# Every second step's products of one-hots and weights on GpSimd instead of VectorE, in a product-key layer

### Which function is being tuned?

```python
    x_norm = x * inv * norm_w
    q = (x_norm @ wq).reshape(B, T, HEADS, 2, DIM_KEY)
    sim = jnp.einsum('bthpd,hkpd->pbthk', q, keys)
    s1, i1 = jax.lax.top_k(sim[0], K)
    s2, i2 = jax.lax.top_k(sim[1], K)
    all_idx = (i1[..., :, None] * NUM_KEYS + i2[..., None, :]).reshape(B, T, HEADS, K * K)
    all_scores = (s1[..., :, None] + s2[..., None, :]).reshape(B, T, HEADS, K * K)
    final_scores, pk = jax.lax.top_k(all_scores, K)
    final_idx = jnp.take_along_axis(all_idx, pk, axis=-1)
    wd = expert_down[final_idx]
    wu = expert_up[final_idx]
    hidden = jnp.einsum('btd,bthkd->bthk', x_norm, wd)
    hidden = jax.nn.gelu(hidden, approximate=False)
    hidden = hidden * jax.nn.relu(final_scores)
    out = jnp.einsum('bthk,bthkd->btd', hidden, wu)
```

### What was edited?

`hw` of every odd step is made by GpSimd, which begins when `hi` of the step is ready; VectorE goes on with `lo`. TensorE waits for both. Even steps are as before. The semaphores `hi_made`, `lo_made` and `hot_odd` are new.

```diff
@@ -1591,7 +1591,11 @@
 
     def spread(i, k):
         n, step = k % 2, NS * i + k
-        e.wait_ge(s["hot_ready"], step + 1)
+        if n:
+            e.wait_ge(s["lo_made"], step // 2 + 1)
+            e.wait_ge(s["hot_odd"], step // 2 + 1)
+        else:
+            e.wait_ge(s["hot_ready"], step // 2 + 1)
         if step > 1:
             e.wait_ge(s["weighed_hid"], step - 1)
         for t in range(SUB):
@@ -1666,12 +1670,17 @@
             e.wait_ge(s["n_turned"], NT)
         elif step > 1:
             e.wait_ge(s["g_done"], step - 1)
-        e.tensor_tensor(m.hi[n], m.iotax[:, 0:NC, :], one(m.turn[i % 2][:, 0, cols], NC), ALU.is_equal).then_inc(*own.up())
-        e.tensor_tensor(m.lo[n], m.iotax, one(m.turn[i % 2][:, 1, cols], P), ALU.is_equal)
-        e.wait_ge(own.sem, own.n)
-        e.tensor_tensor(m.hw[n], bcast(m.hi[n], "p (o a) t -> p o a t", [P, 3, NC, SUB], o=1),
-                        bcast(m.wpart[i % 2][:, :, cols], "p m (o t) -> p m o t", [P, 3, NC, SUB], o=1), ALU.mult
-                        ).then_inc(s["hot_ready"], 1)
+        q = e.tensor_tensor(m.hi[n], m.iotax[:, 0:NC, :], one(m.turn[i % 2][:, 0, cols], NC), ALU.is_equal)
+        if n:
+            q.then_inc(s["hi_made"], 1)
+            e.tensor_tensor(m.lo[n], m.iotax, one(m.turn[i % 2][:, 1, cols], P), ALU.is_equal).then_inc(s["lo_made"], 1)
+        else:
+            q.then_inc(*own.up())
+            e.tensor_tensor(m.lo[n], m.iotax, one(m.turn[i % 2][:, 1, cols], P), ALU.is_equal)
+            e.wait_ge(own.sem, own.n)
+            e.tensor_tensor(m.hw[n], bcast(m.hi[n], "p (o a) t -> p o a t", [P, 3, NC, SUB], o=1),
+                            bcast(m.wpart[i % 2][:, :, cols], "p m (o t) -> p m o t", [P, 3, NC, SUB], o=1), ALU.mult
+                            ).then_inc(s["hot_ready"], 1)
 
     def weigh(i, k):
         t0 = (i % 2) * P + k * SUB
@@ -1717,6 +1726,18 @@
     e.wait_ge(s["ld_store"], 16 * NT)
 
 
+def keyed_pool(e, m, s):
+
+    for step in range(1, NS * NT, 2):
+        i, cols = step // NS, slice(step % NS * SUB, (step % NS + 1) * SUB)
+        e.wait_ge(s["hi_made"], step // 2 + 1)
+        if step > 1:
+            e.wait_ge(s["g_done"], step - 1)
+        e.tensor_tensor(m.hw[1], bcast(m.hi[1], "p (o a) t -> p o a t", [P, 3, NC, SUB], o=1),
+                        bcast(m.wpart[i % 2][:, :, cols], "p m (o t) -> p m o t", [P, 3, NC, SUB], o=1), ALU.mult
+                        ).then_inc(s["hot_odd"], 1)
+
+
 
 
 
@@ -1733,6 +1754,7 @@
             experts1_pool(e, m, s)
             mix_pool(e, m, s, m.mixb2, 1)
             iotax_pool(e, m, s)
+            keyed_pool(e, m, s)
 
         def sp_program(e):
             attention_sp(e, m, s, io)
```

More of the change, by code:

```diff
@@ L244 @@
 wkey_done wkey_copied scaled_n n_turned xn_ready
-sims_done sims_copied sims_taken packs_ready packs_turned w_copied turn_copied rest_taken kept hot_ready g_done weighed_hid
+sims_done sims_copied sims_taken packs_ready packs_turned w_copied turn_copied rest_taken kept hi_made lo_made hot_odd hot_ready g_done weighed_hid
 hid_done gelu_done out0_done out1_done out_added ld_store
```

### What did one profiled run look like?

One profiled execution on the slowest core, in us unless ns is written; L12 is line 12 of the kernel. 1 busy time (PEld: TensorE's weight loads), 2 busy tenths in 40 slices (PEclk: granted clock), 3 DMA queues, 4 the chain that ended last, 5 costly groups with the idle time before them and its releaser, 6 DMA issues.

```text
span 2194.2 us, 35767 instructions
## 1 busy us (share of the span) xinstructions
PE 1911.8 (87%) x12508; PEld 1443.0 (66%) x12508; DVE 1337.9 (61%) x5345; ACT 451.1 (21%) x1512; POOL 142.8 (7%) x166
## 2 busy tenths in 40 slices
PE   7868599999649999992699798997998989979899
PEld 3435366666545555561588686786786877868688
DVE  6983422222253333336968859779688697795992
ACT  5872133333221222212301001001010010000100
POOL 0000111111221111104000000000000000000000
PEclk9995699999858999996768759668586696775868
DMA  8000511212281111125100000000000000000000
GB/s 266 11 2 29 180 33 31 73 35 68 86 291 35 33 35 33 33 73 170 58 2 1 6 1 1 6 1 6 2 1 6 1 1 6 1 6 1 1 6 6
DMA packets 57747, 89.69 MB, mean 41 GB/s; under 512 B 6501, under 2 KB 42213, under 8 KB 57190
## 3 DMA queue, kind: packets, MB, share of 16 engines
q1 hardware_dynamic: 50758, 68.80, 9.3%
q0 software_dynamic: 6816, 18.62, 3.0%
HBM read 70.88 MB, written 16.52 MB: 40 GB/s over the span
## 4 chain that ended last, share of the span: by engine, by line
PE 57%; DVE 30%; issue 2%; DMA 1%; POOL 1%; ACT 1%; DVEq 0%; POOLq 0%; ACTq 0%
PE banks L1599 16%; PE banks L1145 9%; PE banks L891 7%; PE banks L873 6%; PE banks L1399 5%; PE banks L1560 4%; DVE hs L1437 3%; DVE hs L1424 3%; PE banks L1183 3%; DVE ht L1427 2%; DVE hs L1419 2%; DVE hs L1432 2%; DVE ybias L1480 2%; DVE weights L1476 2%; DVE ybias L1486 2%
## 5 line engine op out<-in xcount | busy, mean ns | idle before, releaser
L1599 PEld LDWEIGHTS banks<-att 128*128 128x128 bf16 x6144 | 424.4, 154 | 68.6 <-issue 39.4
L1599 PE MATMUL banks<-att 128*128 128x32 bf16 x6144 | 427.1, 251 | 21.8 <-DVE att L1672 21.8
L1560 PE MATMUL banks<-weights 128*128 128x256 f32 x1024 | 311.1, 452 | 0.0
L1560 PEld LDWEIGHTS banks<-weights 128*128 128x128 f32 x1024 | 227.3, 228 | 35.0
L1580 PE MATMUL banks<-weights 128*128 128x256 f32 x1024 | 245.9, 386 | 0.8 <-ACT weights L1319 0.8
L1680 DVE TENSOR_TENSOR weights<-weights,banks 128x512 f32<-128x512 f32 x128 | 87.9, 687 | 224.7 <-PE banks L1599 224.6
L1580 PEld LDWEIGHTS banks<-weights 128*128 128x128 f32 x1024 | 200.6, 196 | 30.6 <-issue 1.2
L1635 ACT ACTIVATE weights<-banks 128x512 f32<-128x512 f32 x128 | 76.4, 597 | 533.1 <-PE banks L1580 533.1
L1670 DVE TENSOR_TENSOR att<-weights,xg 128x2048 bf16<-128x2048 bf16 x128 | 155.9, 1218 | 0.0
L891 PE MATMUL banks<-weights,tokens 128*128 x312 | 145.8, 611 | 0.7 <-DVE tokens L916 0.7
L873 PE MATMUL banks<-weights,ht 128*128 x624 | 142.9, 382 | 2.6 <-ACT ht L957 2.6
(11 more groups left out here) (249 smaller groups left out, 2429.6 us busy)
## 6 DMA issues: line engine op xcount, KB each, us to landing
rows_out<-ys SPq DMA_DIRECT2D x78, 128.0 KB, 1.7
weights<-in_w1T SPq DMA_DIRECT2D x8, 1024.0 KB, 13.6
weights<-in_w2T SPq DMA_DIRECT2D x8, 1024.0 KB, 12.6
weights<-in_W SPq DMA_DIRECT2D x16, 512.0 KB
weights<-in_W SPq DMA_DIRECT2D x8, 1024.0 KB
weights<-in_downT SPq DMA_DIRECT2D x4, 1024.0 KB, 5.2
weights<-in_up SPq DMA_DIRECT2D x4, 1024.0 KB, 5.9
weights<-in_xT SPq DMA_DIRECT2D x4, 512.0 KB, 5.5
```

The costliest lines, as they stand in the source:

```text
L1560: x = e.matmul(banks[:, B_OUT + n, 0:D], m.hid[:, c, n * P:(n + 1) * P], m.up[:, c, :], start=(c == 0), stop=(c == NC - 1))
L1599: x = e.matmul(banks[:, B_G + n, t * NC:(t + 1) * NC], m.lo[n][:, :, t], m.hw[n][:, part, :, t], start=(part == 0), stop=(part == 2))
```

### How fast was the old version?

| | |
|---|---|
| median of 3 runs | 2195.51 us (2190.45 to 2200.77) |
| profiled execution | 2195.46 us, span 2194.2 us |
| PE busy | 1911.8 us (87%) |
| DVE busy | 1337.9 us (61%) |
| POOL busy | 142.8 us (7%), none of it after the experts but one iota |
| chain that ended last | PE 57%, DVE 30% |
| L1669 `hi`, L1670 `lo`, L1672 `hw` on DVE | mean 418, 1218, 951 ns |
| L1680 `weigh` on DVE | mean 687 ns; idle before it 224.7 us, 224.6 of them ended by PE L1599 |

### Faster or slower?

Run time went up by 1.1%.

The changed kernel takes 2220.48 us (median of 4 runs, 2217.26 to 2224.86), the kernel before 2196.37 us beside it: a ratio of 1.0113, with a 95% interval of 1.0080 to 1.0146. It is slower by 24.1 us.

The account below looks back on a forecast made before the run. It took TensorE to set the pace. Late steps cost 10 us over eight groups plus three of some 1 us, 13 us; waiting behind the compare (0.6) makes 26. Forecast 2219 us, between 2203 and 2233 with 8 chances in 10.

Parts of the forecast that it names:

- almost nothing of what VectorE saves lies on the path: 64 times 0.95 us leave VectorE, but TensorE's small products were held up by VectorE for only 21.8 us.
- the fourth step breaks even: Fourth step of a group: GpSimd can begin at 1680.73 and breaks even only at about 2.1 us.
- later odd steps have room: Later odd steps of a group: the sixth's compare starts at 1686.98, TensorE reaches it near 1692.6.
- three more steps are late: Last group, with no similarity products between steps: three more steps late by some 1 us each.
- the product at 3.4 us: GpSimd's product in odd steps, estimated at 3.4 us; 1.3 us late in the fourth step, 10 us over eight groups.
- 1.14 us more if it waits behind the second compare: If VectorE's second compare goes first and GpSimd waits, eleven places lose 1.14 us more: 13 us again.
- the moment it counted from: Fourth step: 1680.73, when VectorE's next operation starts, 0.34 us after the first compare began; GpSimd can begin then.
- the prediction's terms: Fourth step's lateness: 1.3 us with a 3.4 us product, and 1.14 us more if GpSimd waits out the second compare.
- the product waiting out the second compare: Odd steps: VectorE's second compare goes first and GpSimd's product waits; 26 us of loss in all, chance 0.6.
- the two branches: Second compare and product side by side, 13 us of loss; or GpSimd waits the compare out, 26 us in all.
- the exclusion: A VectorE operation with two SBUF inputs and a GpSimd one that reads SBUF exclude each other, by the Trainium skill.

### Why was the prediction right?

The measured cause: the time rises by 24.1 us (2196.37 to 2220.48 us) because eleven of the 64 products that went to GpSimd, the fourth step's of each of the eight groups and three of the last group, come about 2 us too late for TensorE. With only these eleven on GpSimd the kernel took 2220.07 us, and with only the other 53 there 2199.93 us, against 2195.83 us for the kernel before.

- It said that almost nothing of what VectorE saves lies on the path. Right. VectorE lost 61 us of work and waited 67 us longer for TensorE (224.7 to 291.8 us before its `weigh`). TensorE works through the steps on end and is held up by operands in few places; only there does it matter when a product is ready.

- It said that the fourth step breaks even if its product is ready 2.1 us after GpSimd may begin, that later odd steps have room, and that in the last group three more steps are late. Right. In the fourth step TensorE took up its work 0.1 us after VectorE's product before the change, and 0.1 us after GpSimd's after it. In the later odd steps of the first seven groups TensorE has the similarities or outputs to do after VectorE could begin a step: the sixth step's product ended some 1.5 us before TensorE came to it. In the last group there are no similarities, and the sixth, eighth and tenth steps waited 2 us each.

- It put the product at 3.4 us, and at 1.14 us more if it waits behind the second compare. Right in kind, a little long in both. With the second compare moved ahead of the first, and so out of the product's way, the product took 3.12 us; beside that compare it took 4.04 us, 0.92 us more. The prediction left out that GpSimd starts 0.16 us after the moment it counted from. Together the three make a fourth step 2.1 us late (with the eleven late products alone on GpSimd it waited 3.08 us, before the change 0.96 us), where the prediction's terms make it 2.4 us. The 3.4 us were an estimate: the one row behind it is an operation of GpSimd that reads nothing (2.49 us for 2048 elements, 1.9 us for 1536), and the step from 1.9 to 3.4 us for two operands was not worked out from any row. The Trainium skill, GPSIMD Engine Reference, "Elementwise — side-by-side cycle accounting", has 4497 ns for a two-input f32 addition of 2048 elements, from which I estimate 3.4 us for 1536; the 3.12 us measured here for bf16 are close.

- It gave a chance of 0.6 to the product waiting out the second compare. This is the branch that came true, and its sum was 26 us of loss against the 24.1 us measured. The stated time, 2219 us, is 23.5 us of loss; it lies between the sums of the two branches (13 and 26 us), and how it was weighed isn't said, so that it came within 1.5 us is in part luck. Both sides of the exclusion were seen: the product loses 0.92 us of 1.05 us shared with a compare that began first, and a compare that begins while the product runs is held until the product is done (1.73 us instead of 0.42 us, or 2.62 us). VectorE's `weigh`, which reads PSUM and only one operand from SBUF, kept its 0.69 us beside the product. By the Trainium skill, SBUF — State Buffer, "SBUF: two separate sides", whichever of the two starts first gets the ports that they share for its whole instruction and the other is blocked. These traces agree, within 0.15 us: a full wait would make the product 4.17 us long (on record 4.04 us) and the compare 1.87 us (on record 1.73 us).

- What the prediction did not name: TensorE also waits 1.1 us before the second step of each group, 9 us in all. It costs little. The fourth step was some 1 us late even before the change, because of what VectorE does between the third step's operands and the fourth's (it splits weights and adds the outputs of the group before; in the first group, which has no outputs to add, the wait was 0.5 us). A wait of that size before the second step only takes the place of the one before the fourth. With the eleven late products back on VectorE, TensorE still waited before the second step, but no longer before the fourth, and its waits were 23.7 us in all, against 21.8 us before the change.

What stays open: with 53 products on GpSimd the kernel is still 0.19% slower (0.06% to 0.31%), some 4 us. The waits of 1.9 us are part of it at most; no run shows the rest.

### What carries over to other kernels?

Before work is moved to a slower engine to unload a busy one, look at whether the busy engine waits for the bottleneck: then the move saves nothing, and its price is set by the few places where the result is needed soonest. Cost it there, as the time from the last input to the result, not by its share of busy time. And look at what the two engines read meanwhile: if they can't read side by side, the work is not run in parallel but in a queue, and the moved operation and its neighbours take each other's time.

### What did the runs show of the hardware?

The profile books the time in which an operation is held as busy time: 4.04 us for a product that takes 3.12 us alone, 1.73 us for a compare that takes 0.42 us. A long record beside another engine's operation is not yet the cost of the operation. Making the second compare ahead of the first in the odd steps won nothing (2224.97 us): the product then took 3.12 us, but it started later, since the two compares and the product follow one another as well.

TensorE's clock also moved the last group a little in the profiled executions. In the changed kernel's, eight passes for the outputs between late steps of that group took 3.62 us near 2190 us, at a granted clock of 0.53, close to the lower of its two levels (1.2 and 2.4 GHz). At the corresponding place before (near 2164 us) the same took 1.96 us at a granted clock of 1.00, the higher level. In both, TensorE had worked through twelve such passes and 48 small products just before, so these rows don't show why the level differed. Over 2185 to 2223 us the granted clock was 0.84, over 2155 to 2194 us before the change 0.91. Of the four executions of the changed kernel, the two with a mean granted clock of 0.814 took 2217.3 and 2217.5 us, the two with 0.801 and 0.806 took 2223.5 and 2224.9 us, and the profiled one is the last of these. So the clock goes with a part of the 29.4 us between the two profiled executions; the median of 24.1 us needs no more than the 24.7 us of waits.
